# A two-layer graph network on one core: two rounds in each loop body of VectorE, ScalarE and TensorE

## What was changed

Each of the three loops runs over pairs of rounds, and its body holds the round twice, with `odd` 0 and 1. The number of rounds is asserted to be even. ScalarE's and TensorE's bodies are wrapped in the same way as VectorE's, which is shown.

```diff
+    assert R % 2 == 0 and R_ALL % 2 == 0
...
-                        with dve.Fori(0, rounds) as r:
-                            dn = dense_no(dve, r)
-                            dn1 = dense_no(dve, r + 1)
-                            for k in range(ORDER):
...
+                        with dve.Fori(0, dve.snap(rounds // 2)) as pair:
+                            for odd in range(2):
+                                r = dve.snap(pair * 2 + odd)
+                                dn = dense_no(dve, r)
+                                dn1 = dense_no(dve, r + 1)
+                                for k in range(ORDER):
...
-                        with act.Fori(0, rounds) as r:
+                        with act.Fori(0, act.snap(rounds // 2)) as pair:
+                            for odd in range(2):
+                                r = act.snap(pair * 2 + odd)
...
-                        with pe.Fori(0, rounds) as r:
-                            dn = dense_no(pe, r)
-                            for k in range(PER_ROUND - 1):
-                                sparse_slot(l, r, k, dn, None)
-                            head = dense_slot(l, r, dn)
-                            sparse_slot(l, r, PER_ROUND, dn, head)
+                        with pe.Fori(0, pe.snap(rounds // 2)) as pair:
+                            for odd in range(2):
+                                r = pe.snap(pair * 2 + odd)
+                                dn = dense_no(pe, r)
+                                for k in range(PER_ROUND - 1):
+                                    sparse_slot(l, r, k, dn, None)
+                                head = dense_slot(l, r, dn)
+                                sparse_slot(l, r, PER_ROUND, dn, head)
```

More of the change, by code:

```diff
@@ L976, in _ @@
                         take_mean(l, sparse_block(dve, zero, 0), 0)
-                        with dve.Fori(0, rounds) as r:
-                            dn = dense_no(dve, r)
-                            dn1 = dense_no(dve, r + 1)
-                            for k in range(ORDER):
[L981 to L986, removed]
-                                if first:
[L988 to L994, removed]
-                                    split()
[L996 to L1006, removed]
@@ new lines, in _ @@
+                        with dve.Fori(0, dve.snap(rounds // 2)) as pair:
[4 more added lines that the diff above has]
+                                for k in range(ORDER):
+                                    build = first and k in GROUP_AT
+                                    if k < PER_ROUND:
+                                        compare_block(sparse_block(dve, r, k + 1))
+                                    if k != PER_ROUND - 1:
+                                        compare_rest()
+                                    take_logits(l)
+                                    if first:
+                                        keep_z(block_of(dve, r, dn, k + 1), (k + 1) % 2)
+                                    if build:
+                                        g = GROUP_AT[k]
+                                        of = dn if g else dn1
+                                        window_keys(of, g, 0)
+                                    take_weights()
+                                    if first and k:
+                                        split()
+                                    if build:
+                                        window_keys(of, g, 1)
+                                    combine_half(0)
+                                    take_mean(l, block_of(dve, r, dn, k + 1), (k + 1) % 2)
+                                    if first and k == PER_ROUND - 1:
+                                        dve.sem_inc(s_zused, 1)
+                                    combine_half(1)
+                                    if not first:
+                                        result()
+                                if first:
+                                    split()
@@ L1138, in _ @@
                                 move_pair(0, j)
-                        with act.Fori(0, rounds) as r:
[L1140 to L1181, removed]
-                                    if not first:
[L1183 to L1190, removed]
@@ new lines, in _ @@
+                        with act.Fori(0, act.snap(rounds // 2)) as pair:
+                            for odd in range(2):
+                                r = act.snap(pair * 2 + odd)
+                                dn = dense_no(act, r)
+                                dn1 = dense_no(act, r + 1)
+                                for k in range(ORDER):
+                                    blk = block_of(act, r, dn, k)
+                                    dense = k == PER_ROUND - 1
+                                    build = first and k in GROUP_AT
+                                    if not first:
+                                        fetch(block_of(act, r, dn, k + 1), (k + 1) % 2, "z")
+                                        fetch(blk, 0, "x")
+                                        if k < 2:
+                                            load_counts(dn, k + 1)
+                                        elif not dense:
+                                            load_counts(dn1, 0)
+                                    if dense:
+                                        for g in range(2, 4):
+                                            fill_stage(g)
+                                    copy_mean()
+                                    if dense:
+                                        for g in range(4, 6):
+                                            fill_stage(g)
+                                    if build and GROUP_AT[k] == 0:
+                                        take(act, s_ast, 16)
+                                    exps()
+                                    if dense:
+                                        for g in range(6, 8):
+                                            fill_stage(g)
+                                    scale_z(l, k % 2)
+                                    if dense:
+                                        for g in range(8, 10):
+                                            fill_stage(g)
+                                    if first and k:
+                                        finish(l, block_of(act, r, dn, k - 1))
+                                    if dense:
+                                        for g in range(10, STAGES):
+                                            fill_stage(g)
+                                    copy_z()
+                                    if build:
+                                        for j in range(PAIRS_IN[GROUP_AT[k]]):
+                                            move_pair(GROUP_AT[k], j)
+                                        if GROUP_AT[k] == PER_ROUND - 1:
+                                            store_counts(dn)
+                                    if k == PER_ROUND - 2:
+                                        if not first:
+                                            take(act, s_ald, 3 * 16)
+                                        for g in range(2):
+                                            fill_stage(g)
+                                    begin(l)
+                                    if not first or k == ORDER - 1:
+                                        finish(l, blk)
+                                    if first and k == 2:
+                                        act.sem_inc(s_zkept, 1)
```

## The computation

```python
for l in range(2):
    logits = z @ envW[l] + envb[l]
    weights = softmax(logits)                       # 4 experts
    agg = scatter_mean(z[col], row, N)              # mean over the edges of a node
    combined = concatenate([agg, z], axis=-1)
    outputs = einsum('nd,kdo->nko', combined, W[l]) + z[:, None, :]
    z = relu(einsum('nk,nko->no', weights, outputs))
return x + z
```

## Baseline

| | before |
|---|---|
| median of 3 runs | 2635.82 us (2630.73 to 2646.17) |
| the profiled execution, its own time | 2624.12 us |
| its span | 2622.3 us |
| granted clock of TensorE, mean | 0.841 |
| PE busy | 1735.2 us (66%) |
| DVE (VectorE) busy | 846.1 us (32%) |
| ACT (ScalarE) busy | 487.2 us (19%) |
| POOL (GpSimd) busy | 1316.5 us (50%) |
| instruction queues q8 and q14 | 14 and 16 packets, 0.23 and 0.12 MB |

### Profiler output for the unedited kernel

One profiled execution on the slowest core, in us unless ns is written; L12 is line 12 of the kernel. 1 busy time (PEld: TensorE's weight loads), 2 busy tenths in 40 slices (PEclk: granted clock), 3 DMA queues, 4 the chain that ended last, 5 costly groups with the idle time before them and its releaser, 6 DMA issues. The chain is left out here.

```text
span 2622.3 us, 35021 instructions
## 1 busy us (share of the span) xinstructions
PE 1735.2 (66%) x7932; PEld 1198.3 (46%) x7933; DVE 846.1 (32%) x2003; ACT 487.2 (19%) x1092; POOL 1316.5 (50%) x1335
## 2 busy tenths in 40 slices
PE   2257777677778767778734657656766747567577
PEld 1135545445545545545523444434544535445344
DVE  6533344344344343244311222222222222222222
ACT  4212212212213222222200111111101101101111
POOL 4564654654654554655445454454444444454453
PEclk9998888888889888889866878878878878788788
DMA  6664654654654654655595555555555555455554
GB/s 224 217 180 147 189 157 139 192 154 134 193 168 136 189 175 129 181 164 151 170 362 151 145 165 159 152 156 155 153 162 159 160 156 158 141 161 149 156 164 120
DMA packets 187474, 437.39 MB, mean 167 GB/s; under 512 B 42533, under 2 KB 80704, under 8 KB 187445
## 3 DMA queue, kind: packets, MB, share of 16 engines
q0 software_dynamic: 103968, 340.30, 45.1%
q10 hardware_dynamic: 46200, 63.82, 7.2%
q1 hardware_dynamic: 37276, 32.92, 4.0%
HBM read 388.35 MB, written 48.58 MB: 167 GB/s over the span
## 5 line engine op out<-in xcount | busy, mean ns | idle before, releaser
L796 POOL DMA_INDIRECT ring<-zp_dram,gather_idx x1296 | 1274.7, 984 | 1224.0 <-POOLq L98 649.6
L1239 PE MATMUL agg_ps<-ring,onehot 128*128 x1404 | 516.9, 392 | 176.9 <-PEq L98 112.0
L1277 PE MATMUL agg_ps<-zp,stage 128*128 128x258 f32 x1176 | 397.3, 365 | 190.4 <-PEq L98 102.0
L1312 PE MATMUL mix_ps<-w_sb,turned_z 128*128 128x512 f32 x784 | 477.2, 717 | 10.0 <-issue 10.0
L941 DVE SCALAR_TENSOR_TENSOR mix<-mix_ps,wts,mix 128x256 f32<-128x256 f32 x392 | 189.2, 483 | 839.2 <-DVEq L98 625.5
L1239 PEld LDWEIGHTS agg_ps<-ring,onehot 128*128 128x128 f32 x1404 | 304.1, 217 | 268.7 <-issue 267.2
L1244 PE MATMUL agg_ps<-ring,onehot 128*128 x1404 | 403.0, 310 | 13.5 <-issue 13.3
L1312 PE MATMUL mix_ps<-w_sb,turned_m 128*128 128x512 f32 x784 | 392.6, 601 | 6.8 <-PEq L98 6.8
L1277 PEld LDWEIGHTS agg_ps<-zp,stage 128*128 128x128 f32 x1176 | 265.7, 226 | 264.3 <-issue 263.5
L1244 PEld LDWEIGHTS agg_ps<-ring,onehot 128*128 128x128 f32 x1404 | 304.3, 217 | 77.4 <-issue 77.3
L1279 PE MATMUL agg_ps<-zp,stage 128*128 128x256 f32 x1176 | 338.9, 315 | 0.0
(11 more groups left out here) (158 smaller groups left out, 869.5 us busy)
## 6 DMA issues: line engine op xcount, KB each, us to landing
ring<-zp_dram,gather_idx POOLq DMA_INDIRECT x1296
zp_dram<-zp SPq DMA_DIRECT2D x7, 1792.0 KB, 6.6
zp_dram<-parts ACTq DMA_DIRECT2D x49, 256.0 KB
a_dram<-counts_sb ACTq DMA_DIRECT2D x12, 784.0 KB
zp<-zp_dram SPq DMA_DIRECT2D x5, 1792.0 KB, 18.0
counts_sb<-a_dram ACTq DMA_DIRECT2D x25, 272.0 KB
z_dram<-z_out ACTq DMA_DIRECT2D x49, 128.0 KB
z_in<-z_dram ACTq DMA_DIRECT2D x49, 128.0 KB, 2.9
```

Source lines behind the costliest of these rows:

```text
L796: pool.indirect_dma_start(out=ring[:, k, t, 0:2 * D].bitcast(F32), out_offset=None, in_=zp_dram[l], in_offset=bass.IndirectOffsetOnAxis(ap ...
L1239: mm = pe.matmul(agg_ps[:, bank, 0:D + 2], onehot[:, place, t, :], rows[:, :, D:2 * D + 2], start=place == 0 and t == 0, stop=True, skip_g ...
L1277: pe.matmul(agg_ps[:, bank, 0:D + 2], stage[:, g % 2, i, :], zp[:, c, D:2 * D + 2], start=c == 0, stop=True, skip_group_check=True)
L1312: mm = pe.matmul(mix_ps[i][:, :], (turned_z, turned_m)[what][:, c, :], w[:, i * HALF:(i + 1) * HALF], start=what == 0 and c == 0, stop=wha ...
```

## On the chip

Slower: a run takes 1.6% more time than it did.

| | before | after |
|---|---|---|
| median | 2637.39 us (2616.85 to 2672.96, 10 runs) | 2680.92 us (2661.68 to 2691.99, 10 runs) |
| the profiled execution, its own time | 2624.12 us | 2665.72 us |
| its span | 2622.3 us | 2662.9 us |
| granted clock of TensorE, mean | 0.841 | 0.830 |
| PE busy | 1735.2 us | 1770.2 us |

The change makes the kernel slower: ratio 1.0162, 95% interval 1.0122 to 1.0202, or 43 us (32 to 53). The runs of before are more than on the page of before, so its median is a little different.

What follows compares the result with a forecast made beforehand. It took VectorE's start of each round to lie on the path: 12 jumps saved at 0.4 us, at most 4.8 us, less 1.7 us register work, net 3 us of 2636; forecast 2632 us, 8 times in 10 between 2614 and 2668.

Steps and rivals of the forecast that it cites:

- the price of a jump after the change: End of each round on VectorE: each remaining jump back still costs about 0.4 us, branch record 0.069 us included.
- VectorE's start of a round lies on the path: Start of each round: TensorE's first matmul waits for VectorE's one-hot rows, TensorE idle 3.52 us, VectorE 2.32 us.
- TensorE's jump hides behind VectorE's wait: End of each round: TensorE's own jump falls inside its 3.52 us wait for VectorE's rows, so adds no time.
- ScalarE's jump ends before its next product is needed: End of each round on ScalarE: its jump is over before its next product is needed; no size given.
- The saving: VectorE's round ends: 24 jumps become 12, at most 4.8 us, less 1.7 us of added register work; net 3 us.
- The path to the slower side: Jumps back: doubled bodies may be fetched again, 5 us for each of 12, ending about 2696 us; slower chance 0.26.

## Review

### Why the prediction was wrong

The prediction was 2632 us, between 2614 and 2668, with 0.58 for a time within 0.5% of the kernel before; the kernel measured 2681 us for 2637, 1.6% slower.

- **The step that failed: the price of a jump after the change.** The prediction took each jump that stays at its price in the trace of before, about 0.4 us between VectorE's branch and its next instruction, and only counted fewer of them. In the kernel after, a jump that stays costs VectorE 2.8 us in the first layer and 3.3 to 3.8 in the second, and TensorE's branch 3.8 us (0.2 before). The main cause is that the doubled bodies are no longer kept by the engines (ScalarE's in the second layer is), so the jump back has to wait for instructions that are fetched again: the two instruction queues moved 149 and 117 packets in place of 14 and 16, and with VectorE's loop alone in pairs two or three packets begin in each of its ten waits at a jump. That kernel took 26 us (16 to 35) more than the kernel before, and with one round in each body and instructions added that never run, it took 91 us (73 to 110) more, so it is the length of the body and not the pairing.
- **That VectorE's start of a round lies on the path** was right, and it is why its fetch counts. From the end of VectorE's round to TensorE's first matmul on fetched rows a jump now takes 6.3 us in the first layer and 7.0 in the second (means of five), where 4.05 and 3.74 were usual. Five times 2.3 and five times 3.3 us, less the 12 other rounds' 0.14 and 0.36 us, is 25 us. With VectorE alone in pairs these distances are 6.4 and 7.0 us, which is by the same sum 25 of its 26 us.
- **That TensorE's jump hides behind VectorE's wait** was true for 0.2 us and is not for 3.8: with TensorE alone in pairs the kernel took 16 us (6 to 26) more. In the first layer it then idles 4.3 to 5.2 us at a jump and computes at the lower clock behind it (granted 0.53), and the first matmul on fetched rows comes 2.2 us later; in the second layer 0.2 us later. With both in pairs the two delays run side by side in the first layer, and the first matmul comes no later than with VectorE alone (6.3 us and 6.4).
- **That ScalarE's jump ends before its next product is needed** is not settled: its doubled body costs it 2.4 to 2.6 us at a jump of the first layer, and with ScalarE alone in pairs the kernel took 10 us (1 to 19) more, without a later start of TensorE on fetched rows; where these arise is not shown.
- **The saving** had the right size. In the second round of a pair VectorE idles 2.1 us instead of 2.6 in the first layer and 1.97 instead of 2.31 in the second, so 0.3 to 0.5 us are saved 12 times, some 5 us with the added register work taken off; 3 us of it reach the first matmul. The jumps are 22 before and 10 after, not 24 and 12, which changes nothing.
- **The path to the slower side** that was named, bodies too long to be kept, is the one that happened, and was given a chance of 0.26. Its price was an estimate of 5 us for 12 jumps, or 2696 us, which no row of the kernel before shows; measured were 2.8 to 3.8 us on VectorE and 3.8 on TensorE at 10 jumps, and 2681 us. The reading behind it stood in the page of before: 14 instruction packets in a run of 24 rounds mean that the loops are kept, and nothing said that twice the length would be.

The Trainium skill says on this (Runtime: NRT & Kernel Launch, Instruction fetch mechanics): "Branching breaks sequential prefetch." By that section a branch to a target outside what the engine holds waits for a fetch, which VectorE's 2.8 to 3.8 us, with packets of its instruction queue in them, bear out; the 512 instructions that the Trainium skill gives there for most engines are more than VectorE kept here, where 427 were fetched again.

Left open: the delay at the first matmul accounts for 25 us of 43 (32 to 53). In the two profiled executions the rounds of the first layer take 22 us more together (1065.2 and 1087.2) and those of the second 14 (1113.4 and 1127.1); the delays are 10 and 14 of these. So what is not accounted for lies in the first layer and behind it, as far as one execution of each can show. TensorE's busy time is 35 us higher for the same instructions, and its mean granted clock 0.830 for 0.841; but of the busy time 13 us are in the first layer's rounds and 26 in the second's, so it does not follow the time lost, and how much of it lies on the path was not measured.

### What to carry to other kernels

Before a loop's body is made longer, look at the instruction queues of the page: if they move little while the loop runs many rounds, the body is kept by the engine, and a longer one may not be, which the price of a jump does not show beforehand. Here a jump in a kept body cost VectorE 0.3 to 0.4 us, and in one that was not, about 3 us and more, so halving the number of jumps could save 5 us and cost many times that. Price the new state of a cost, not the old one times a smaller count.

### What the runs showed of the hardware

- In instructions of the built program, VectorE kept loop bodies of 391 and 339 and fetched 427, 471, 515 and 571 again; ScalarE kept 237 and fetched 329 again, though that is less than VectorE kept; TensorE kept 908 and 864 (matmuls with their weight loads) and fetched 1814 and 1726 again. Instructions that never run count.
- TensorE's wait is seen in its branch record (3.8 us), VectorE's and ScalarE's only between the branch (0.06 us) and the next record.
- A packet of q8, which carried TensorE's instructions, was 16.4 KB (2.44 MB in 149), and one of q14, VectorE's and ScalarE's, 8.2 KB (0.96 MB in 117).
- Behind an idle time of 4.35 us TensorE was granted 0.51 of its clock, and the same products took 3.75 us for 1.96.
